# Layer 2 mixer: gates and C rows ahead of rotation, first pairs read by DVE, first score ahead of adding

## Chip, cores, metric

The program runs on 8 cores of one Trainium2 chip. Core c works on sequence c mod 4 of four, alone and with no exchange between cores; each sequence is worked on twice and four results are used. The time is the device time of the slowest core, in microseconds.

## What is computed

Four layers, each a mixer and a feed-forward half, over a sequence of 512 tokens with 128 channels. The change is in the mixer of layer 2: on one normed input an attention with 16 heads of 8 (4 key heads, RMS norm of queries and keys, rotation) and, beside it, a selective state scan with 128 channels and 128 states.

```python
q = (xa @ Wq).reshape(B, L, H, hd).transpose(0, 2, 1, 3)
...
q = rms(q, qn_w)
k = rms(k, kn_w)
...
q = q * cos + rotate_half(q) * sin
k = k * cos + rotate_half(k) * sin
...
dr, Bs, Cs = (xp[..., :R], xp[..., R:R + N], xp[..., R + N:])
sel = jax.nn.sigmoid((xn @ Wsel + bsel) * sel_gate)
xn = xn * sel
imp = jax.nn.sigmoid(xn @ Wimp + bimp)
delta = jax.nn.softplus(dr @ Wdt + bdt)
gate = jax.nn.sigmoid(xn @ Wg + bg)
xn = xn * gate
Bs = Bs * imp
Cs = Cs * imp
def step(h, inputs):
    dt, bt, ct, xt = inputs
    dA = jnp.exp(dt[:, :, None] * A)
    h = dA * h + dt[:, :, None] * bt[:, None, :] * xt[:, :, None]
    y = jnp.sum(h * ct[:, None, :], axis=-1)
    return (h, y)
```

The mixer's result is half the attention's projection plus half the scan's.

## The kernel before

Each half of a layer is a function that writes out one list of instructions for every engine; nothing reorders them, and engines meet at named counters (`wait_ge`). In `layer2_mixer` channels lie on the 128 partitions and the 512 tokens along them. A state n of all channels is one row of 512 columns, so the scan over the tokens is one scan instruction of DVE per row. The 128 states are worked on in 64 pairs.

**Setup.** PE projects q, k, v (L1273), then sel, dr, B and C (L1277 to L1280). DVE copies q, k, v out of PSUM (L1603), norms the heads (to L1620), rotates them (L1627 to L1635), and splits queries and keys into three bf16 parts (cast L1642, rest L1646), laid out with repeats into `q_split` and `k_split` (L1652), so that one bf16 product of depth 72 gives an accurate score. Then it counts `split_ready` and does the gates: xn times sel (L1661), delta (L1664, L1666), B and C times imp (L1670, L1671), xn times g (L1673). PE makes the projections for delta, imp and g in between (L1282, L1284, L1285), ACT the sigmoids (L1448, L1456, L1458) and the softplus (L1460, L1462). SP stores the gated B and C rows to DRAM (L1547), since a row has to be spread over all partitions: B's come back as `in_row`, two rows a load (L1553). C's rows come in two ways: DVE casts C into three bf16 parts (L1678, L1683, in place in `CT`, after waiting that the stores are done), which SP groups (L1559) for PE to spread into PSUM by a product with `three_hot` (`spread`, L1304); or as `out_row` from DRAM (L1566). At last DVE makes delta and u = delta times xn (L1688, L1691), counts `scan_inputs`, and copies the four turned key heads out of PSUM (L1697).

**A pair p.** ACT writes two rows of decays into PSUM (`decays`, L1472), when the scan before is done; POOL makes two input rows, in-row times u (`make_inputs`, L1525), three pairs ahead; DVE scans (`scan`, L1752), which gives two state rows. Each is multiplied by its C row: in pairs of the list `SHARED`, row 0 by DVE (`read_out`, L1763) with the row that PE spread, and row 1 by POOL with an out-row (L1537); in other pairs both by DVE, with two rows from PE in banks 3 and 4. PE adds both products onto a total (`add`, L1375) by products with the identity, one pair behind.

**Attention beside it.** A table gives each pair the attention tiles that start there: none in pairs 0 and 1 (`FIRST` is 2), then one and two in turn, 64 in all. For a tile PE makes a score (L1315) into bank 3, DVE its maximum (`highest`, L1704), and 18 tiles later PE and ACT make the exponentials. PE turns two query heads a pair (`turn_queries`, L1291), which ACT copies (L1477). A score waits until the maximum before it has been taken, the second tile of a pair therefore for the first. Within a pair DVE does the first maximum, its read-out, the second maximum, then the next scan.

Of the kernel before, what the change touches and what calls it, by code (L numbers as in the profile page):

```python
# [13 lines left out]
P = 128  # L14
# [1118 lines left out]
def layer2_mixer(nc, m):  # L1133
# [40 lines left out]
    with ExitStack() as ctx:  # L1174
# [9 lines left out]
        keys_copied, query_copied = L.counter("keys_copied"), L.counter("query_copied")  # L1184
# [71 lines left out]
        imp, gate_g = spent[0][:, 0, :], spent[0][:, 1, :]  # L1256
        hidden = spent[1][:, 0:FC, :]
        bank = m.bank
        y = xr
        att = xr  # L1260

        with nc.Block() as block:
            @block.tensor
            def _(pe):
# [92 lines left out]
                def spread_out(p):  # L1357
# [3 lines left out]
                    if p not in SHARED:  # L1361
                        pe.wait_ge(top_ready, TILES)
# [71 lines left out]
            def _(act):  # L1434
# [10 lines left out]
                root(1, ms[:, :])  # L1445
                root(2, msq[:, :])
                act.wait_ge(in_made, 1)
                nc.scalar.activation(sel[:, :], bank[5][:, :], ACT.Sigmoid, scale=col('sel_gate'), bias=sel_bias[:, :])\  # L1448
                    .then_inc(sel_ready, 1)
                act.wait_ge(in_made, 2)  # L1450
                nc.scalar.activation(drT[:, :], bank[2][0:R, :], ACT.Copy).then_inc(rows_copied, 1)
# [29 lines left out]
                copy_queries(0)  # L1481
                for p, step in enumerate(steps):
                    if p + 1 < PAIRS:
                        decays(p + 1)
                    if p:
                        copy_queries(p)
# [18 lines left out]
            def _(pool):  # L1505
# [12 lines left out]
                pool.wait_ge(scan_inputs, 1)  # L1518
                def make_inputs(p):
# [50 lines left out]
            def _(dve):  # L1570
# [52 lines left out]
                dve.drain()  # L1623
                half = HD // 2
# [1117 lines left out]
```

## Time and profile before

| what | value |
|---|---|
| median of 3 runs (lowest, highest) | 932.27 us (931.34, 933.11) |
| profiled execution, its own time | 935.7 us |
| its span, on the slowest core (6) | 933.7 us |
| spans of cores 0 to 7 | 923.6, 929.4, 932.2, 932.2, 922.0, 929.1, 933.7, 931.9 us |
| busy on core 6: PE, PE weight load, DVE, ACT, POOL | 61%, 33%, 71%, 45%, 31% |
| layer 2 mixer on core 6, q/k/v copies to end of the scan stage | 256.0 to 562.4 us |

Shares of busy time are means over stages with different limits. The timeline shows, for one core, when each instruction starts, how long it works, how long its engine was idle before it and what ended that. The clock (PEclk) is the TensorE clock that was granted, as a share of 2.4 GHz; 0.50 is its lower level, 1.2 GHz.

### The profile page before, as it was taken

The page shows a single profiled execution, that of the slowest core. Times are in us where ns is not written, and L with a number is a line of the kernel's source. Part 1 is how long each engine was busy: PE and PEld are TensorE (multiplying, and loading weights), DVE is VectorE, ACT ScalarE, POOL GpSimd, SP SyncE. Part 2 cuts the span into 40 slices and gives each one's busy share as a digit, 9 for nine tenths or more (in the row PEclk, how much of TensorE's full clock was granted, in tenths as well). Part 3 has the DMA queues.
Part 4 walks back from the last instruction along what each step waited for, and adds up shares of the span by engine and source line. Part 5 has one row for each costly group of instructions (what it writes and reads, how often), then busy time and mean ns, then how long its engine had stood idle before and what let it go on. Part 6 is the DMA issues. An engine that isn't in the chain of part 4 may idle for free. (4 is left out here: it accounts for less than half of the span.)

```text
span 933.7 us, 10151 instructions; the slowest of 8 cores (922.0 to 933.7 us)
## 1 busy us (share of the span) xinstructions
PE 571.2 (61%) x2675; PEld 309.4 (33%) x2685; DVE 667.6 (71%) x1963; ACT 423.3 (45%) x1072; POOL 289.3 (31%) x290
## 2 busy tenths in 40 slices
PE   4699779759443859797979867688951000000475
PEld 2467553239311313232323324445630000000264
DVE  4721346363485999999998892686758999999555
ACT  3343247513234525454545532365635666666012
POOL 0000000011005989897986760200005222210100
PEclk9789959959665998999998998677865555555565
DMA  8600050000009987877795630000000000000100
GB/s 232 182 13 2 18 162 1 1 1 1 1 22 194 244 210 171 196 170 176 178 191 123 153 51 0 1 0 1 1 1 1 1 1 1 0 1 1 45 1 12
DMA packets 27361, 64.47 MB, mean 69 GB/s; under 512 B 3740, under 2 KB 6696, under 8 KB 27176
## 3 DMA queue, kind: packets, MB, share of 16 engines
q1 hardware_dynamic: 27304, 63.83, 28.5%
q8 instruction: 22, 0.36, 0.2%
q14 instruction: 35, 0.29, 0.1%
HBM read 62.64 MB, written 0.79 MB: 68 GB/s over the span
## 5 line engine op out<-in xcount | busy, mean ns | idle before, releaser
L1525 POOL TENSOR_TENSOR L_W<-l2a_in_row,l2a_uT 128x512 f32<-128x512 f32 x128 | 160.7, 1280 | 43.6 <-DMA l2a_in_row<-l2a_row_store 43.6
L1752 DVE TENSOR_TENSOR_SCAN L_W<-psum,L_W 128x1024 f32<-128x1024 f32 (+1 forms) x82 | 147.1, 1813 | 15.2 <-ACT psum L1472 11.2
L1375 PE MATMUL psum<-l2a_products,ident 128*128 128x512 f32 x256 | 129.1, 629 | 2.7 <-POOL l2a_products L1537 2.3
L2255 ACT ACTIVATE l3a_ring<-l3a_pre 128x32 f32<-128x32 f32 x512 | 106.0, 232 | 49.4 <-DVE l3a_pre L2304 49.1
L2304 DVE TENSOR_TENSOR_SCAN l3a_pre<-psum,l3a_ring 128x64 f32<-128x64 f32 x512 | 121.2, 278 | 5.0 <-POOL l3a_ring L2265 0.8
L1472 ACT ACTIVATE psum<-l2a_deltaT,side_by_side 128x511 f32<-128x511 f32 x128 | 83.8, 683 | 87.9 <-DVE L_W L1752 87.9
L2241 PE MATMUL psum<-turned,l3a_xr 128*128 128x128 f32 x8 | 2.1, 441 | 157.7 <-DVE l3a_xr L2316 157.7
L1537 POOL TENSOR_TENSOR l2a_products<-L_W,l2a_out_row 128x512 f32<-128x512 f32 x53 | 67.3, 1269 | 49.2 <-DVE L_W L1752 44.2
L2265 POOL TENSOR_TENSOR l3a_ring<-l3a_x_in,side_by_side 128x256 f32<-128x256 f32 x64 | 39.1, 622 | 89.8 <-DVE l3a_pre L2304 78.9
L1375 PEld LDWEIGHTS psum<-l2a_products,ident 128*128 128x128 f32 x256 | 49.6, 201 | 49.3 <-issue 43.7
L1495 ACT ACTIVATE l2a_exps<-psum 128x512 f32<-128x512 f32 x64 | 38.2, 597 | 42.8 <-PE psum L1339 33.6
L1045 POOL CAST l1b_ones<-ones 128x128 bf16<-128x128 f32 x1 | 0.3, 290 | 184.3 <-SPq L954 184.3
L2241 PEld LDWEIGHTS psum<-turned,l3a_xr 128*128 128x128 f32 x8 | 1.8, 327 | 158.4 <-DVE l3a_xr L2316 158.4
L2295 DVE SCALAR_TENSOR_TENSOR l3a_scrap<-l3a_ring,l3a_c_sum 128x64 f32<-128x64 f32 x256 | 51.7, 202 | 0.2 <-ACT l3a_ring L2255 0.2
L1763 DVE TENSOR_TENSOR l2a_products<-L_W,psum 128x512 f32<-128x512 f32 (+1 forms) x64 | 49.4, 772 | 2.6 <-PE psum L1304 1.0
L1704 DVE TENSOR_REDUCE l2a_top<-psum 128x1 f32<-128x512 f32 x64 | 43.1, 673 | 6.0 <-PE psum L1315 5.9
L1315 PE MATMUL psum<-l2a_k_turned,l2a_q_turned 72*128 72x512 bf16 x64 | 25.7, 402 | 27.8 <-DVE l2a_top L1704 26.7
L1304 PE MATMUL psum<-l2a_grouped,l2a_three_hot 96*128 96x512 bf16 x75 | 28.6, 405 | 22.0 <-DVE l2a_products L1763 18.7
L668 DVE SCALAR_TENSOR_TENSOR l0b_y<-psum,l0b_gates,l0b_y 128x128 f32<-128x128 f32 x32 | 9.0, 345 | 44.2 <-PE psum L581 44.2
L837 ACT ACTIVATE l1a_weights<-psum 128x512 f32<-128x512 f32 x64 | 33.7, 601 | 9.1 <-PE psum L791 9.1
L619 ACT ACTIVATE l0b_hidden<-psum,cols 128x512 f32<-128x512 f32 x32 | 21.9, 687 | 30.2 <-PE psum L590 29.5
L218 ACT ACT_TABLE_LOAD x8 | 10.3, 1283 | 48.9 <-PEq L954 11.2
(556 smaller groups left out, 1197.5 us busy)
## 6 DMA issues: line engine op xcount, KB each, us to landing
l2a_in_row<-l2a_row_store SPq DMA_DIRECT2D x64, 512.0 KB, 4.7
l2a_out_row<-l2a_row_store SPq DMA_DIRECT2D x53, 256.0 KB, 4.7
side_by_side<-in_side_by_side_dram SPq DMA_DIRECT2D x1, 2321.0 KB
L_W<-in_L_ffn_W_dram SPq DMA_DIRECT2D x1, 2048.0 KB
L_W<-in_L_ffn_wi_dram SPq DMA_DIRECT2D x1, 2048.0 KB, 11.8
l0a_wmod<-in_L_wmod_dram SPq DMA_DIRECT2D x4, 384.0 KB, 8.2
l3b_mask<-_ffn_attention_mask_dram SPq DMA_DIRECT2D x1, 1024.0 KB, 6.6
turned<-in_turned_dram SPq DMA_DIRECT2D x1, 512.0 KB, 6.9
```

Of the source, the lines that this page charges most:

```text
L1375: ins = nc.tensor.matmul(total[:, :], m.ident[:, :], products[:, p % SUMMED, i, :], start=(p == 0 and i == 0), stop=(p == PAIRS - 1 and i ...
L1472: nc.scalar.activation(decay[:, i, 1:T], deltaT[:, 1:T], ACT.Exp, scale=w['L2_A'][:, n:n + 1]).then_inc(decay_ready, 1)
L1495: nc.scalar.activation(exps[:, u % SLOTS, :], shifted_bank[:, :], ACT.Exp, scale=float(HD ** -0.5))\
L1525: nc.gpsimd.tensor_tensor(inputs[:, n % INPUTS, :], in_row[:, p % LOADS_IN, n % 2, :], uT[:, :], ALU.mult)\
L1537: nc.gpsimd.tensor_tensor(products[:, p % SUMMED, 1, :], state[p % STATES][:, 1, :], out_row[:, k % ROWS_OUT, :], ALU.mult).then_inc(pool_ ...
L1704: nc.vector.reduce_max(top[:, j, h:h + 1], score_bank[:, :], axis=AX.X).then_inc(top_ready, 1)
L1752: nc.vector.tensor_tensor_scan(state[p % STATES][:, rows, :].rearrange(both), decay[:, rows, :].rearrange(both), inputs[:, at + rows.start ...
L1763: nc.vector.tensor_tensor(products[:, p % SUMMED, rows, :], state[p % STATES][:, rows, :], out_rows(p), ALU.mult).then_inc(read, 1)
L2255: nc.scalar.activation(ring[:, (t + 1) % RING, own, 0], pre[:, own, 1], ACT.Tanh).then_inc(step_done[c], 1)
L2265: nc.gpsimd.tensor_tensor(ring[:, t % RING:t % RING + BATCH, :, 1], bc(x_in[:, t:t + BATCH].unsqueeze(2), [P, BATCH, S]), bc(w['L3_Bm'][:, ...
L2295: nc.vector.scalar_tensor_tensor(out=scrap[:, t % 2, :], in0=ring[:, (t + 1) % RING, :, 0], scalar=1.0, in1=c_sum[:, :], op0=ALU.mult, op1 ...
L2304: nc.vector.tensor_tensor_scan(pre[:, own, :].rearrange(flat), decay[:, own, :].rearrange(flat), ring[:, t % RING, own, :].rearrange(flat) ...
```

## The change

Six edits, all in `layer2_mixer`.

1. ACT copies q, k and v out of PSUM, and copies dr ahead of sel's sigmoid.
2. DVE does the whole gates block, up to delta and u, right behind the norm of the heads; rotation, parts and layouts come after it. The rest of C's parts goes to a tile of its own, so the wait for the stores goes.
3. The first split part of queries and keys is laid out by ACT. ACT also copies the four turned keys.
4. Pairs 0 and 1 leave `SHARED`: DVE reads both rows. (The list had 53 pairs and has 51; pair 45 is in neither.)
5. PE makes the first score when pair 1 is read, ahead of the adding of pair 0. Pair 0 turns two query heads, not four, so each later pair's two come one pair later.
6. POOL waits for the splits before its first inputs.

```diff
-        begin = 0 if p == 0 else KV + 2 * (p - 1)
-        return range(min(KV + begin, QK), min(KV + (KV if p == 0 else begin + 2), QK))
+        return range(min(KV + 2 * p, QK), min(KV + 2 * p + 2, QK))
-    SHARED = [p for p in range(PAIRS) if p < busy or p % 5 in (1, 3)]
+    SHARED = [p for p in range(PAIRS) if FIRST <= p < busy or p > busy and p % 5 in (1, 3)]
...
             def _(pe):
+                pe.wait_ge(gates_ready, 2)
+                pe.wait_ge(scan_inputs, 1)
                 pe.wait_ge(split_ready, 1)
-                pe.wait_ge(abs_ready, 1)
-                pe.wait_ge(gates_ready, 2)
+                pe.wait_ge(first_parts_set, 1)
                 for i in range(KV):
                     turn(i)
-                pe.wait_ge(keys_copied, KV)
-                pe.wait_ge(scan_inputs, 1)
...
+                spread_out(0)
+                pe.wait_ge(keys_copied, KV)
                 turn_queries(0)
-                spread_out(0)
                 for p, step in enumerate(steps):
                     if step:
-                        if step[0] == 0:
-                            scores(0)
                         scores(step[0] + 1)
                         attend(step[0])
                     if p + 1 < PAIRS:
                         spread_out(p + 1)
+                    if p == FIRST - 1:
+                        pe.wait_ge(read, FIRST)
+                        scores(0)
...
             def _(act):
                 root(1, ms[:, :])
+                act.wait_ge(qkv_made, 1)
+                for k in range(2):
+                    nc.scalar.activation(qkv[:, 2 * k:2 * k + 2, :], bank[k][:, 0:384].rearrange("p (j c) -> p j c", j=2), ACT.Copy)\
+                        .then_inc(qkv_ready, 1)
                 root(2, msq[:, :])
...
                 decays(0)
-                copy_queries(0)
+                act.wait_ge(first_parts_ready, 1)
+                nc.scalar.activation(block_of(k_split, 0), repeated(k_part, 0, NT * KV), ACT.Copy)
+                nc.scalar.activation(block_of(q_split, 0), repeated(q_part, 0, NT * H), ACT.Copy).then_inc(first_parts_set, 1)
+                for i in range(KV):
+                    act.wait_ge(parts_turned, i + 1)
+                    nc.scalar.activation(k_turned[0:USED, i, :], key_bank[i][0:USED, :], ACT.Copy).then_inc(keys_copied, 1)
...
             def _(pool):
                 pool.wait_ge(scan_inputs, 1)
+                pool.wait_ge(split_ready, 1)
...
             def _(dve):
-                dve.wait_ge(qkv_made, 1)
-                for k in range(2):
-                    nc.vector.tensor_copy(qkv[:, 2 * k:2 * k + 2, :], bank[k][:, 0:384].rearrange("p (j c) -> p j c", j=2))
-                dve.drain()
+                dve.wait_ge(qkv_ready, 2)
...
                 for k in range(PARTS):
-                    nc.vector.tensor_copy(parts[:, k, :], CT[:, :])
-                    dve.drain()
-                    if k == 0:
-                        dve.wait_ge(rows_stored, 32)
+                    nc.vector.tensor_copy(parts[:, k, :], CT[:, :] if k == 0 else rest_of_C[:, :])
+                    dve.drain()
                     if k < PARTS - 1:
-                        nc.vector.tensor_tensor(CT[:, :], CT[:, :], parts[:, k, :], ALU.subtract)
+                        nc.vector.tensor_tensor(rest_of_C[:, :], CT[:, :] if k == 0 else rest_of_C[:, :], parts[:, k, :], ALU.subtract)
                         dve.drain()
```

DVE's list in the setup, before, around the end of the splits (`L_W` holds, among others, the tiles sel, imp, B and C):

```order
L1652 COPY l2a_q_split<-l2a_q_part 128x64x24
L1652 COPY l2a_k_split<-l2a_k_part 128x48x8
L1655 COPY l2a_v_ones<-l2a_qkv 128x16x8
L1661 TENSOR_TENSOR l2a_xnT<-l2a_xnT,L_W 128x512
L1664 TENSOR_SCALAR l2a_deltaT<-psum,cols 128x512
L1666 SCALAR_TENSOR_TENSOR L_W<-l2a_deltaT 128x512
L1670 TENSOR_TENSOR L_W<-L_W 128x512
L1671 TENSOR_TENSOR L_W<-L_W 128x512
```

And now, from the last norm of the heads on:

```order
L1634 TENSOR_TENSOR l2a_qkv<-l2a_qkv,repeated 128x4x128
L1634 TENSOR_TENSOR l2a_qkv<-l2a_qkv,repeated 128x4x32
L1640 TENSOR_TENSOR l2a_xnT<-l2a_xnT,L_W 128x512
L1643 TENSOR_SCALAR l2a_deltaT<-psum,cols 128x512
L1645 SCALAR_TENSOR_TENSOR L_W<-l2a_deltaT 128x512
L1649 TENSOR_TENSOR L_W<-L_W 128x512
L1650 TENSOR_TENSOR L_W<-L_W 128x512
```

The gates (L1661, now L1640) have moved from behind the v copy to right behind the norm. Now, around the end of the gates block:

```order
L1657 CAST l2a_parts<-l2a_products 128x512
L1665 SCALAR_TENSOR_TENSOR l2a_deltaT<-l2a_deltaT,L_W 128x512
L1668 TENSOR_TENSOR l2a_uT<-l2a_deltaT,l2a_xnT 128x512
L1674 TENSOR_TENSOR L_W<-l2a_qkv,rope 128x320
L1675 TENSOR_TENSOR L_W<-l2a_qkv,rope 128x320
L1677 TENSOR_TENSOR l2a_rot<-L_W 128x80x4
```

The rotation (L1627, now L1674), which followed the norm, stands behind u.

PE's list from the turned keys on, before (`l2a_k_split` rows turn keys, `l2a_q_split` rows queries, `three_hot` rows spread C, `products` rows add, `k_turned` with `q_turned` is a score):

```order
L1291 MATMUL psum<-l2a_identb,l2a_k_split 72x128 x16
L1291 MATMUL psum<-l2a_identb,l2a_q_split 72x128 x16
L1304 MATMUL psum<-l2a_grouped,l2a_three_hot 128x512 x3
L1291 MATMUL psum<-l2a_identb,l2a_q_split 72x128 x8
L1375 MATMUL psum<-l2a_products,ident 128x512 x2
L1315 MATMUL psum<-l2a_k_turned,l2a_q_turned 128x512 x2
L1304 MATMUL psum<-l2a_grouped,l2a_three_hot 128x512
L1291 MATMUL psum<-l2a_identb,l2a_q_split 72x128 x8
```

And now:

```order
L1299 MATMUL psum<-l2a_identb,l2a_k_split 72x128 x16
L1311 MATMUL psum<-l2a_grouped,l2a_three_hot 128x512 x2
L1299 MATMUL psum<-l2a_identb,l2a_q_split 72x128 x8
L1311 MATMUL psum<-l2a_grouped,l2a_three_hot 128x512 x3
L1322 MATMUL psum<-l2a_k_turned,l2a_q_turned 128x512
L1299 MATMUL psum<-l2a_identb,l2a_q_split 72x128 x8
L1382 MATMUL psum<-l2a_products,ident 128x512 x2
L1322 MATMUL psum<-l2a_k_turned,l2a_q_turned 128x512
L1311 MATMUL psum<-l2a_grouped,l2a_three_hot 128x512
L1299 MATMUL psum<-l2a_identb,l2a_q_split 72x128 x8
```

The first score was behind the adding of pair 0; it is now ahead of it, with two query heads turned in between, and two addings stand between the second score and the third.

ACT's list at the start of the pairs, before (`deltaT` rows are decays):

```order
L1464 ACTIVATE psum<-ones 128x2
L1472 ACT_TABLE_LOAD
L1472 ACTIVATE psum<-l2a_deltaT,side_by_side 128x511 x2
L1477 ACTIVATE l2a_q_turned<-psum 72x512 x4
L1472 ACTIVATE psum<-l2a_deltaT,side_by_side 128x511 x4
```

And now:

```order
L1484 ACT_TABLE_LOAD
L1484 ACTIVATE psum<-l2a_deltaT,side_by_side 128x511 x2
L1494 ACTIVATE l2a_k_split<-l2a_k_part 128x48x8
L1495 ACTIVATE l2a_q_split<-l2a_q_part 128x64x24
L1498 ACTIVATE l2a_k_turned<-psum 72x512 x4
L1484 ACTIVATE psum<-l2a_deltaT,side_by_side 128x511 x2
L1489 ACTIVATE l2a_q_turned<-psum 72x512 x2
```

Between the decays of pair 0 and those of pair 1 stand the first split part and the four keys; two query heads have moved behind the latter.

## Rows read from the trace of the kernel before

**Rows 1.** Windows: setup, and fifth scan to end of scan stage; busy us (instructions), PEclk, DMA.
```profile
256.00:287.76 31.76, 13.30 (x46) 5.77 (x45) 24.28 (x50) 13.48 (x20) 2.60 (x3) 0.61 0.27 72
...
307.31:562.40 255.09, 208.43 (x693) 76.98 (x703) 235.04 (x236) 122.26 (x196) 208.27 (x168) 0.95 0.73 166
```

**Rows 2.** Timeline, DVE in the setup: start us, us, engine, line, operation, [idle before <-releaser].
```profile
262.03 0.49 DVE L1627 TENSOR_TENSOR L_W<-l2a_qkv,rope 128x320 f32<-128x320 f32 x1
...
265.45 0.22 DVE L1642 CAST l2a_k_part<-l2a_rot 128x128 bf16<-128x128 f32 x1
...
268.94 0.56 DVE L1652 COPY l2a_q_split<-l2a_q_part 128x1536 bf16<-128x1536 bf16 x1
...
271.28 0.69 DVE L1661 TENSOR_TENSOR l2a_xnT<-l2a_xnT,L_W 128x512 f32<-128x512 f32 x1 [0.19 <-issue]
...
274.92 0.69 DVE L1670 TENSOR_TENSOR L_W<-L_W 128x512 f32<-128x512 f32 x1 [1.34 <-ACT L_W L1456]
...
276.56 0.69 DVE L1673 TENSOR_TENSOR l2a_xnT<-l2a_xnT,L_W 128x512 f32<-128x512 f32 x1 [0.34 <-ACT L_W L1458]
...
278.39 0.69 DVE L1683 TENSOR_TENSOR L_W<-L_W,l2a_parts 128x512 f32<-128x512 f32 x1 [0.63 <-DMA l2a_row_store<-L_W]
...
282.54 2.48 DVE L1697 CAST l2a_k_turned<-psum 72x512 bf16<-72x512 f32 x4
...
287.76 2.29 DVE L1752 TENSOR_TENSOR_SCAN L_W<-psum,L_W 128x1024 f32<-128x1024 f32 x1 [2.74 <-POOL L_W L1525]
```

**Rows 3.** Timeline of the same stretch, the other engines.
```profile
260.72 0.78 ACT L1448 ACTIVATE L_W<-psum,l2a_sel_bias,cols 128x512 f32<-128x512 f32 x1
...
262.03 1.12 PE L1282 MATMUL psum<-L_W,L_Wdt 64*128 64x512 f32 x2 [1.72 <-ACT L_W L1451]
...
272.02 2.08 PE L1284 MATMUL psum<-l2a_xnT,side_by_side 128*128 128x512 f32 x2 [8.87 <-DVE l2a_xnT L1661]
...
275.64 0.93 SPq L1547 DMA_DIRECT2D l2a_row_store<-L_W  x2
...
285.16 7.42 POOL L1525 TENSOR_TENSOR L_W<-l2a_in_row,l2a_uT 128x512 f32<-128x512 f32 x6 [43.63 <-DMA l2a_in_row<-l2a_row_store]
...
290.34 0.61 PE L1304 MATMUL psum<-l2a_grouped,l2a_three_hot 96*128 96x512 bf16 x1 [2.81 <-DMA l2a_grouped<-l2a_parts]
```

**Rows 4.** Timeline of the first pairs, to the fifth scan.
```profile
295.40 2.29 DVE L1752 TENSOR_TENSOR_SCAN L_W<-psum,L_W 128x1024 f32<-128x1024 f32 x1 [0.74 <-ACT psum L1472]
...
297.11 1.26 POOL L1537 TENSOR_TENSOR l2a_products<-L_W,l2a_out_row 128x512 f32<-128x512 f32 x1 [4.53 <-DMA l2a_out_row<-l2a_row_store]
...
298.52 2.04 PE L1375 MATMUL psum<-l2a_products,ident 128*128 128x512 f32 x2 [2.34 <-POOL l2a_products L1537]
...
299.50 2.38 PE L1375 MATMUL psum<-l2a_products,ident 128*128 128x512 f32 x3
...
302.13 0.69 DVE L1704 TENSOR_REDUCE l2a_top<-psum 128x1 f32<-128x512 f32 x1 [4.44 <-PE psum L1315]
...
303.34 2.28 DVE L1752 TENSOR_TENSOR_SCAN L_W<-psum,L_W 128x1024 f32<-128x1024 f32 x1
...
304.15 1.94 PE L1375 MATMUL psum<-l2a_products,ident 128*128 128x512 f32 x4
...
307.31 2.28 DVE L1752 TENSOR_TENSOR_SCAN L_W<-psum,L_W 128x1024 f32<-128x1024 f32 x1
```

**Rows 5.** Prices: a two-row read (timeline), and ACT's bf16 layout (groups by shape).
```profile
555.10 1.22 DVE L1763 TENSOR_TENSOR l2a_products<-L_W,psum 128x1024 f32<-128x1024 f32 x1
...
L828 ACT ACTIVATE l1a_k_split<-l1a_k_part 128x768 bf16<-128x768 bf16 x3 | 2.3, 832 | 3.4 <-DVEq L874 3.4
```

**Rows 6.** Windows of one us: the granted clock in two places.
```profile
263.00:264.00 1.00, 0.15 (x1) 0.00 (x0) 0.93 (x3) 0.00 (x0) 0.00 (x0) 0.91 0.00 0
...
301.00:302.00 1.00, 1.00 (x3) 0.15 (x1) 0.00 (x0) 0.00 (x0) 0.81 (x1) 0.82 1.14 195
```

**Rows 7.** Window of core 0, from its fifth scan to the same instruction.
```profile
304.48:559.40 254.92, 209.29 (x693) 77.18 (x703) 234.13 (x236) 122.10 (x196) 207.58 (x167) 0.95 0.64 166
```

More of the change, by code:

```diff
@@ L1256, in layer2_mixer @@
         imp, gate_g = spent[0][:, 0, :], spent[0][:, 1, :]
+        rest_of_C = products[:, SUMMED - 1, 1, :]
         hidden = spent[1][:, 0:FC, :]
@@ L1260, in layer2_mixer, with block_of, repeated @@
         att = xr
+        def block_of(split, i):
+            blocks = split[:, :, :].rearrange("p x (a c d) -> p x a c d", a=PARTS, c=PARTS)
+            return blocks[:, :, i, :, :] if split is q_split else blocks[:, :, :, i, :]
+        def repeated(part, i, heads_in):
+            return bc(part[:, i, :].rearrange("p (x d) -> p x d", d=HD).unsqueeze(2), [P, heads_in, PARTS, HD])
         with nc.Block() as block:
@@ L1360, in spread_out @@
                         pe.wait_ge(read, p)
-                    if p not in SHARED:
+                    if p >= busy and p not in SHARED:
                         pe.wait_ge(top_ready, TILES)
@@ L1623, in _ @@
                 dve.drain()
+                dve.wait_ge(sel_ready, 1)
+                dve.wait_ge(in_made, 4)
+                nc.vector.tensor_tensor(xnT[:, :], xnT[:, :], sel[:, :], ALU.mult).then_inc(sel_used, 1)
+                dve.drain()
+                dve.wait_ge(gates_made, 1)
+                nc.vector.tensor_scalar(deltaT[:, :], bank[6][:, :], col('bdt'), None, ALU.add)
+                dve.drain()
+                nc.vector.scalar_tensor_tensor(out=softplus[:, :], in0=deltaT[:, :], scalar=-1.0, in1=deltaT[:, :],
+                                               op0=ALU.mult, op1=ALU.max).then_inc(abs_ready, 1)
+                dve.wait_ge(rows_copied, 3)
+                dve.wait_ge(gates_ready, 1)
+                nc.vector.tensor_tensor(BT[:, :], BT[:, :], imp, ALU.mult).then_inc(rows_gated, 1)
+                nc.vector.tensor_tensor(CT[:, :], CT[:, :], imp, ALU.mult).then_inc(rows_gated, 1)
+                dve.wait_ge(gates_ready, 2)
+                nc.vector.tensor_tensor(xnT[:, :], xnT[:, :], gate_g, ALU.mult)
+                dve.drain()
+                for k in range(PARTS):
+                    nc.vector.tensor_copy(parts[:, k, :], CT[:, :] if k == 0 else rest_of_C[:, :])
+                    dve.drain()
+                    if k < PARTS - 1:
+                        nc.vector.tensor_tensor(rest_of_C[:, :], CT[:, :] if k == 0 else rest_of_C[:, :], parts[:, k, :], ALU.subtract)
+                        dve.drain()
+                dve.sem_inc(rows_split, 1)
+                dve.wait_ge(log_ready, 1)
+                nc.vector.scalar_tensor_tensor(out=deltaT[:, :], in0=deltaT[:, :], scalar=0.0, in1=softplus[:, :],
+                                               op0=ALU.max, op1=ALU.add)
+                dve.drain()
+                nc.vector.tensor_tensor(uT[:, :], deltaT[:, :], xnT[:, :], ALU.mult)
+                dve.drain()
+                dve.sem_inc(scan_inputs, 1)
                 half = HD // 2
@@ L1643, in _ @@
                     dve.drain()
+                    if i == 0:
+                        dve.sem_inc(first_parts_ready, 1)
                     if i < PARTS - 1:
@@ L1647, in _ @@
                         dve.drain()
[L1648 removed]
+                for i in range(1, PARTS):
                     for split, part, heads_in in ((q_split, q_part, NT * H), (k_split, k_part, NT * KV)):
[L1650 to L1653 removed]
+                        nc.vector.tensor_copy(block_of(split, i), repeated(part, i, heads_in))
                 dve.wait_ge(constants_ready, 1)
```

46 lines of the change are left out of this document (5 added, 41 removed).

## Prediction

> **What bounds the kernel now.** The busy shares of the page, in the table above, come first: no engine is near the whole span, not even DVE, so the bound changes from stage to stage and the stage of the change has to be read by itself. The view of busy time by stretch, on the slowest core [rows 1], cuts layer 2's mixer. In the setup, 31.76 us from the q/k/v copies to the first scan, DVE works 24.28 us and PE runs at a mean granted clock of 0.61. In the 255.09 us from the fifth scan to the end of the scan stage DVE works 235.04 us and PE has 0.95.
>
> The timeline of the setup [rows 2] shows DVE walking one chain: rotation from 262.03, the splits, then from 271.28 the gates, B and C rows, delta and u, at 282.54 the key copies, and at 287.76 the first scan, after 2.74 us of waiting for POOL. The other engines' rows [rows 3] say why POOL is late: the rows are stored at 275.64, and its first product starts at 285.16, on a row read back from DRAM. So DVE's order sets when the rows leave, the rows set POOL, and POOL sets the first scan. In the first pairs [rows 4] DVE's longest hole is 4.44 us before the first maximum at 302.13: PE has the adding of pair 0 ahead of the first score, and that adding waited for a POOL product, which waited 4.53 us for an out-row (297.11).
>
> Does a gain ahead of the fifth scan reach the end? Core 0 starts that scan at 304.48, 2.83 us ahead of core 6's 307.31, and needs 254.92 us from there to the same instruction [rows 7], against 255.09 [rows 1]. The stage neither absorbs an earlier start nor adds to it. So I count up to the fifth scan, on core 6.
>
> **The change, part by part.**
>
> *q/k/v copies to ACT.* Two PSUM copies leave DVE for ACT, which is idle there; the nearest ACT row lays 768 columns in 0.832 us [rows 5], and two copies of 384 are those columns with one start more, about 1.1 us. DVE's own two copies were no shorter: they stood between 256.0, where the setup's stretch begins, and the first step of the norm 1.1 us later. 0, between -0.2 and +0.2.
>
> *Gates ahead of rotation.* DVE starts them at about 262.05, where rotation began, if sel is there. Sel was there at 261.5 (260.72 and 0.78). ACT now makes the dr copy ahead of it, 512 columns, so less than the 0.832 us of 768: sel comes at 262.0 to 262.3, and DVE loses 0 to 0.3 us; I take 0. PE's imp projection then starts at 262.8. The granted clock is 0.91 of full even from 263 to 264 [rows 6], so I price it by the full-level row at 262.03, 1.12 us, instead of 2.08 us at 272.02 [rows 3]. It was 3.64 us from the first gate step (271.28) to the B product (274.92), which waited for imp: now 0.96 less, 2.68, so the B product starts at 264.7 and ends at 265.4. From there it was 1.64 us to the gate step (276.56), 0.34 of them a wait for g [rows 2]; g is there in time now, so the step starts at 266.05. From it to the key copies it was 276.56 to 282.54, 5.98 us, with a 0.63 us wait for the stores in it; the rest of C now goes to a tile of its own and that wait goes: 5.35 us. The scan's inputs are set at 271.4, where they were set at 282.5. If PE has fallen to its half level, 1.2 GHz, when it makes g, g comes up to 0.96 us later, of which 0.7 are not covered by the two products: a loss of 0 to 0.7; I take 0, as g's projection follows imp's without a pause.
>
> *Rotation and splits behind them.* They took 262.03 to 271.28, 9.25 us. The first split part goes to ACT, one of three pairs of copies; its larger copy takes 0.56 us, and a third of all from 268.94 to 271.28 is 0.78 [rows 2]. I take 0.65: 8.6 us are left, and DVE is through at 280.0. The key copies (2.48 us) leave DVE too. ACT may begin its part when the first casts are done, 3.6 us into this work (265.45 and 0.22), at 275.1. The nearest ACT row lays 128x768 in 0.832 us [rows 5], so 1536 and 384 columns need at most 2.5 us: ready at 277.6, 2.4 us before DVE. PE waits for both, so ACT's part costs 0 under that cover and, without it, what it is late.
>
> By that row ACT needs about three times DVE's time for such a copy. The Trainium skill (ScalarE: Activation LUTs, Rules for kernel authors) gives simple element work to VectorE, up to about 3 times faster in bf16, and the trace's ratio agrees; by that rule the split stays on DVE and the sum below is 0.65 us smaller.
>
> *Rows and POOL.* The stores leave with the B product, at 265.4 instead of 275.64, 10.2 us earlier. Behind them on SP come four in-rows, twelve grouped pieces and the later rows in the same order. The first in-row lands at 285.16 - 10.2 = 274.9, the first group at 290.34 - 10.2 = 280.1. POOL has a new wait, for the splits: behind it stand its input products and, through them, the scans. So POOL starts at 280.0, 5.1 us after its data, and the first scan comes as before 2.60 us after POOL's start: 282.6 instead of 287.76, **-5.2 us**.
>
> *First two pairs read by DVE.* Two out-row loads and two POOL products go; DVE's read of two rows takes 1.22 us instead of 0.69, PE spreads two rows. The price is 2 x 0.53 us, hidden: between scans of these pairs DVE waits for ACT's decays anyway. From the first scan at 287.76 to the third at 295.40 it was 7.64 us, 3.8 a pair, of which the scan is 2.29, so 1.5 us are open. Without the cover it would cost 1.1 us. The third scan starts at 282.6 + 7.6 = 290.2.
>
> *First score ahead of adding.* PE may start it after the second pair is read, at 290.0, does one spread first (0.61 us) and ends it at about 291.2. DVE comes off its third scan at 292.5 and waits no more. First maximum at 292.5 instead of 302.13, fourth scan at 294.2 (held by decays) instead of 303.34: **-9.1 us** so far.
>
> *What is late next.* PE is. Between the second score and the third it has both addings that stood ahead of the first. Query turns end at 292.3. The first adding took from 298.52 to 301.88, 3.36 us, with the clock rising in it [rows 4, 6]; I take that, between 1.94 (304.15, full level, 2.4 GHz) and 3.9 (half level throughout, estimated as twice that). Then second score and spread 0.8, turns 0.6, second adding 1.94, third score 0.4: 299.4. The maximum (0.69) lets the fifth scan start at 300.2, where without PE it were 298.2: 2.0 us given back.
>
> Sum: 307.31 - 300.2 = **7.1 us** less. The profiled execution took 935.7 us (span 933.7), 0.37% over the median of 932.27; from the median, **925.2 us**. Its bounds: 1.4 us more with a full clock in the first adding; less by 0.5 for the first adding, 1.4 for a second one like the first, and 0.7 for g. That is a gain of 4.5 to 8.5 us.
>
> **The rivals.** (a) *PE stays at half level through both addings* and g is late: gain 4.5, 927.8 us. For it: before, the clock rose only after PE had worked without a pause from 298.5 to 301.2. Against: PE now works from 290.0 on.
>
> (b) *The rows are late.* Earlier rows meet other cores' transfers; one out-row kept POOL 4.53 us. The in-rows have 5.1 us of cover, but the first group only 3.6: PE must have spread pair 0 (1.2 us) by 284.9. A group 4 to 8 us late delays the first read, and the scans behind it, by 0.4 to 4.4 us: gain about 4, 928.3 us.
>
> (c) *Slower: PE as the bound of the first pairs.* If the clock stays at 0.50, a pair needs on PE one adding 3.9, a spread 0.61, one and a half scores 0.9 and turns about 1.1, 6.5 us, against 4.0 from 303.34 to 307.31. The gain falls from 4.5 by 2.5 us a pair: it is gone after two more pairs, and with four more the time is 932.3 - 4.5 + 10 = 937.8 us. Against it: that much work is just what was followed by full clock at 302 [rows 6].
>
> (d) *ACT as the bound.* If its copies take three times the rows, split and keys end about 285 and hold the second pair's decays and scan, as they stand ahead of them on ACT. It decides from about 2.3 us beyond the rows on; gain about 6, 926.3 us. The Trainium skill's rule above (ScalarE: Activation LUTs) is the one that this would bear out.
>
> (e) *The gain is lost later in the mixer*, if something there ends at a time of its own: 932.3 us. The equal stretches of two cores speak against it [rows 7].
>
> **How the numbers follow.** What a measurement of this kernel tells from no change is about 0.2%, 1.9 us. Forecast (gain 5.8 to 8.5): 64%. (a) 12%, (b) 11%, (c) 4%, (d) 2%, (e) 5%, a larger gain 2%. Faster by over 0.2%: 0.64 + 0.12 + 0.11 + 0.02 + 0.02 = 0.91; the same 0.05; slower 0.04. The range takes in the forecast's 923.8 with 0.8 us for the spread of the runs below, and (a) and (b) above: 923.0 to 928.6.
>
> **What would show it.** In the new profile, against the q/k/v projection's end: stores about 9.4 us behind it; no wait of DVE for the stores; DVE idle only some 2.6 us ahead of the first scan, released by POOL; imp's projection near 1.1 us; no idle before the first maximum, and a hole of 1 to 3 us before the third, released by PE; fifth scan 44 us after the projection instead of 51.3. I am wrong if POOL's first product waits for a row, if the maximum still waits for an adding of pair 0, or if PE's clock is 0.50 past the sixth scan.

## The result, and the profile after

The changed kernel takes 922.36 us (median; 920.41 the lowest), the kernel before 932.56 in runs beside it: a ratio of 0.9888, with a 95% interval of 0.987 to 0.9907. By that ratio the gain is 10.4 us (8.7 to 12.1); the medians differ by 10.2. The ratio leaves out two of the six runs, in which four cores had a lower granted clock and the time was 935 us. The prediction said 925.2 us, 923.0 to 928.6: the direction was right and the gain too small, and the time lies below the range. Its profiled execution took 921.55 us, span 919.8 us on core 3; core 6, on which the prediction counted, has 914.6.

Two windows of core 6 answer to [rows 1]: from the q/k/v copies to the fifth scan, and from there to the end of the scan stage.

```profile
254.89:297.30 42.41, 20.33 (x72) 8.72 (x71) 34.62 (x52) 24.69 (x38) 18.09 (x15) 0.67 0.54 148
297.30:550.80 253.50, 208.56 (x711) 77.05 (x711) 233.11 (x236) 123.28 (x198) 204.83 (x165) 0.96 0.56 165
```

The first was 51.31 us and is 42.41, 8.9 less where 7.1 were forecast. The second was 255.09 and is 253.50, 1.6 less where nothing was.

The timeline of the setup on core 6 answers to [rows 2, 3]; the q/k/v copies begin at 254.89.

```profile
260.79 0.69 DVE L1640 TENSOR_TENSOR l2a_xnT<-l2a_xnT,L_W 128x512 f32<-128x512 f32 x1
261.54 1.13 PE L1292 MATMUL psum<-l2a_xnT,side_by_side 128*128 128x512 f32 x2 [1.33 <-DVE l2a_xnT L1640]
...
263.49 0.69 DVE L1649 TENSOR_TENSOR L_W<-L_W 128x512 f32<-128x512 f32 x1 [0.40 <-ACT L_W L1468]
...
264.21 0.94 SPq L1564 DMA_DIRECT2D l2a_row_store<-L_W  x2
...
270.12 0.49 DVE L1674 TENSOR_TENSOR L_W<-l2a_qkv,rope 128x320 f32<-128x320 f32 x1
...
274.25 1.47 ACT L1495 ACTIVATE l2a_q_split<-l2a_q_part 128x1536 bf16<-128x1536 bf16 x1
...
278.75 6.18 POOL L1542 TENSOR_TENSOR L_W<-l2a_in_row,l2a_uT 128x512 f32<-128x512 f32 x5 [38.34 <-DVEq L1702]
...
281.33 2.29 DVE L1759 TENSOR_TENSOR_SCAN L_W<-psum,L_W 128x1024 f32<-128x1024 f32 x1 [2.75 <-POOL L_W L1542]
```

Against 254.89 the stores leave at 9.3 us, rotation begins at 15.2, POOL at 23.9, released by DVE's splits and not by a row, and the first scan at 26.4 (forecast 9.4, 15.4, 24.0 and 26.6). The imp projection takes 1.13 us, the full-level price. ACT's larger split copy takes 1.47 us and is done 2.9 us before DVE's part.

The timeline of the first pairs, same core, answers to [rows 4], and two windows of one us to [rows 6].

```profile
289.09 0.63 PE L1322 MATMUL psum<-l2a_k_turned,l2a_q_turned 72*128 72x512 bf16 x1
...
290.37 3.41 PE L1382 MATMUL psum<-l2a_products,ident 128*128 128x512 f32 x4
291.05 0.67 DVE L1711 TENSOR_REDUCE l2a_top<-psum 128x1 f32<-128x512 f32 x1
...
292.60 2.29 DVE L1759 TENSOR_TENSOR_SCAN L_W<-psum,L_W 128x1024 f32<-128x1024 f32 x1 [0.29 <-ACT psum L1484]
293.62 0.38 PE L1322 MATMUL psum<-l2a_k_turned,l2a_q_turned 72*128 72x512 bf16 x1
293.84 0.38 PE L1311 MATMUL psum<-l2a_grouped,l2a_three_hot 96*128 96x512 bf16 x1
294.06 0.61 PE L1299 MATMUL psum<-l2a_identb,l2a_q_split 128*72 128x128 bf16 x8
294.50 1.94 PE L1382 MATMUL psum<-l2a_products,ident 128*128 128x512 f32 x4
...
296.27 0.38 PE L1322 MATMUL psum<-l2a_k_turned,l2a_q_turned 72*128 72x512 bf16 x1
...
296.69 0.69 DVE L1711 TENSOR_REDUCE l2a_top<-psum 128x1 f32<-128x512 f32 x1 [0.63 <-PE psum L1322]
297.30 2.28 DVE L1759 TENSOR_TENSOR_SCAN L_W<-psum,L_W 128x1024 f32<-128x1024 f32 x1
```

```profile
292.00:293.00 1.00, 1.00 (x2) 0.34 (x1) 0.71 (x2) 0.47 (x1) 1.00 (x2) 0.50 1.10 389
...
294.00:295.00 1.00, 1.00 (x11) 0.70 (x10) 1.00 (x2) 0.52 (x2) 0.95 (x1) 1.00 1.15 166
```

No idle time stands before the first maximum (291.05); the hole before the third is 0.63 us (1.17 on core 3), released by PE. The first adding ran mostly at 0.50 of full clock (1.2 GHz), the second at full clock (2.4 GHz), after PE had worked from 288.69 without a pause.

The rest of the gain sits in one pair. The distances between one scan's start and the next are equal in both kernels on core 6, up to 0.15 us, for all pairs from the fifth to the 46th scan but one: from the thirteenth to the next it was 9.11 us (347.39 less 338.28) and is 7.25 (335.65 less 328.40). That is 1.9 us, of which small differences elsewhere take 0.3 back. The timeline of the kernel before, core 6, DVE and POOL:

```profile
338.28 2.28 DVE L1752 TENSOR_TENSOR_SCAN L_W<-psum,L_W 128x1024 f32<-128x1024 f32 x1
...
341.82 3.91 DVE L1713 TENSOR_SCALAR l2a_top<-l2a_top 128x16 f32<-128x16 f32 x1
341.99 1.25 POOL L1537 TENSOR_TENSOR l2a_products<-L_W,l2a_out_row 128x512 f32<-128x512 f32 x1
343.21 2.49 POOL L1525 TENSOR_TENSOR L_W<-l2a_in_row,l2a_uT 128x512 f32<-128x512 f32 x2
...
347.39 2.29 DVE L1752 TENSOR_TENSOR_SCAN L_W<-psum,L_W 128x1024 f32<-128x1024 f32 x1 [0.31 <-issue]
```

And after:

```profile
328.40 2.28 DVE L1759 TENSOR_TENSOR_SCAN L_W<-psum,L_W 128x1024 f32<-128x1024 f32 x1
...
331.95 0.17 DVE L1720 TENSOR_SCALAR l2a_top<-l2a_top 128x16 f32<-128x16 f32 x1
331.98 2.51 POOL L1542 TENSOR_TENSOR L_W<-l2a_in_row,l2a_uT 128x512 f32<-128x512 f32 x2
332.20 1.12 DVE L1724 CAST l2a_shift<-l2a_top 128x16 bf16<-128x16 f32 x1
333.40 1.13 DVE L1727 TENSOR_TENSOR l2a_top<-l2a_top,l2a_shift 128x16 f32<-128x16 f32 x1
334.60 0.20 DVE L1724 CAST l2a_shift<-l2a_top 128x16 bf16<-128x16 f32 x1
...
335.65 2.29 DVE L1759 TENSOR_TENSOR_SCAN L_W<-psum,L_W 128x1024 f32<-128x1024 f32 x1 [0.31 <-issue]
```

Every fourth head DVE splits 16 maxima into parts: six instructions of 128x16 (L1713 to L1720, now L1720 to L1727), about 0.2 us each when POOL rests. Beside a working POOL they end when POOL's end: the one of 3.91 us at 345.73, POOL at 345.70. POOL was behind there: its product begins 1.4 us after its scan has ended (341.99 against 340.56), where now it begins 0.1 us after. Between the fifth and the thirteenth scan POOL has no idle time at all on seven cores of the kernel before, and 1.1 to 1.7 us on every core of the changed one.

Behind the mixer nothing was changed. There four cores of the profiled execution before took 371 to 372 us where the others took 364; now all take 364 to 366. That is why the two profiles differ by more than the medians do.

### The profile page after: what moved, and what is told of

The parts are those of the page before. It is cut to its first block and busy times, and to the rows that moved or that the text cites. A ratio compares the mean times of both kernels' runs of the same rounds, so it can differ in the third digit from the quotient of the medians.

```text
span 919.8 us, 10160 instructions; the slowest of 8 cores (912.7 to 919.8 us)
## 1 busy us (share of the span) xinstructions
PE 561.6 (61%) x2687; PEld 303.2 (33%) x2687; DVE 663.3 (72%) x1955; ACT 427.9 (47%) x1080; POOL 287.6 (31%) x288
## 5 line engine op out<-in xcount | busy, mean ns | idle before, releaser
L1554 POOL TENSOR_TENSOR l2a_products<-L_W,l2a_out_row 128x512 f32<-128x512 f32 x51 | 64.8, 1271 | 47.2 <-DVE L_W L1759 45.7
```

Of the source, the lines that this page charges most:

```text
L1554: nc.gpsimd.tensor_tensor(products[:, p % SUMMED, 1, :], state[p % STATES][:, 1, :], out_row[:, k % ROWS_OUT, :], ALU.mult).then_inc(pool_ ...
```

## The experiments

Theory 1: the reorder of the setup is worth the 5 us of the first scan, the first score's place the rest. Theory 2: POOL, when it is behind, holds up DVE's small instructions, and this is the gain that was not forecast. The rivals were luck of the clock, and a POOL late by its own start. One table has the times of all runs. Median and ratio (95% interval) are against runs of the kernel before; the other columns are means over the eight cores of the profiled execution, in us: first and fifth scan from the start of the q/k/v copies, the stage from the fifth scan to its end, and the sum of the last two, the mixer.

| kernel | median | ratio | first | fifth | stage | mixer |
|---|---|---|---|---|---|---|
| before | 932.56 | 1 | 31.7 | 50.7 | 254.9 | 305.7 |
| changed | 922.36 | 0.9888 (0.987 to 0.9907) | 26.5 | 42.6 | 253.7 | 296.3 |
| setup alone | 922.57 | 0.991 (0.9878 to 0.9943) | 26.7 | 43.8 | 253.9 | 297.7 |
| reads and score alone | 929.62 | 0.9973 (0.9957 to 0.9989) | 30.8 | 48.6 | 253.8 | 302.4 |
| POOL reads first pairs | 922.69 | 0.990 (0.9883 to 0.9917) | 26.5 | 42.2 | 253.8 | 296.1 |
| score behind | 922.08 | 0.9895 (0.9877 to 0.9913) | 26.6 | 44.3 | 253.6 | 297.9 |
| POOL without wait | 926.0 | 0.9947 (0.9935 to 0.996) | 32.0 | 48.3 | 253.7 | 302.1 |
| adding two late | 926.72 | 0.9945 (0.9931 to 0.9958) | 26.6 | 43.3 | 255.2 | 298.5 |
| split on DVE | 921.95 | 0.9895 (0.9881 to 0.991) | 27.1 | 42.9 | 253.5 | 296.4 |
| POOL behind | 925.95 | 0.9945 (0.9926 to 0.9963) | 26.4 | 42.6 | 257.1 | 299.7 |
| POOL waits for maxima | 911.69 | 0.9788 (0.9775 to 0.9802) | 26.5 | 42.7 | 243.6 | 286.2 |
| before, POOL waits | 922.8 | 0.9902 (0.9882 to 0.9923) | 30.6 | 49.9 | 245.1 | 295.0 |
| first inputs on DVE | 911.29 | 0.9779 (0.9766 to 0.9793) | 25.3 | 41.5 | 243.7 | 285.2 |

Each ratio is against runs of the kernel before beside it. The medians are uncertain by 1 to 3 us and follow the slowest core, which also depends on when each core enters the mixer; differences of 1 to 2 us are read from the last four columns.

**Setup alone** (edit 4 and the score's place of edit 5 undone; the two query heads a pair stay).

```diff
-    SHARED = [p for p in range(PAIRS) if FIRST <= p < busy or p > busy and p % 5 in (1, 3)]
+    SHARED = [p for p in range(PAIRS) if p < busy or p % 5 in (1, 3)]
...
                     if step:
+                        if step[0] == 0:
+                            scores(0)
                         scores(step[0] + 1)
...
-                    if p == FIRST - 1:
-                        pe.wait_ge(read, FIRST)
-                        scores(0)
```

> The changed kernel with edits 4 and 5 undone: pairs 0 and 1 are shared with POOL again, and the first score stands behind the adding of pair 0; edits 1, 2, 3 and 6 stay. Theory (the setup is worth 5.2 us, score and reads the rest): first scan 26.5 us after the q/k/v projection as in the changed kernel, a hole of DVE of 2 to 5 us ahead of the first maximum, released by PE, fifth scan about 46 us after the projection (51.3 before, 43.0 changed), and, as POOL has its two products again, some 8 to 9 us from the twelfth to the thirteenth scan: 5 to 6 us faster than before, ratio 0.994. Rival (the size of the gain is a matter of the clock after the mixer, and of luck): the mixer is 7 to 10 us shorter in this kernel too, or the total doesn't follow the mixer. Rival (the gain of the reorder is taken back by the wait for the adding): fifth scan at 50 to 51 us, ratio 0.999.

The first scan came as expected, the fifth at 43.8 instead of 46, and the thirteenth pair took 7.3 us, not 8 to 9. The timeline of core 1 shows the first pairs:

```profile
287.62 1.28 POOL L1553 TENSOR_TENSOR l2a_products<-L_W,l2a_out_row 128x512 f32<-128x512 f32 x1
...
290.91 3.73 PE L1382 MATMUL psum<-l2a_products,ident 128*128 128x512 f32 x4
...
294.43 0.62 PE L1322 MATMUL psum<-l2a_k_turned,l2a_q_turned 72*128 72x512 bf16 x1
...
295.09 0.69 DVE L1710 TENSOR_REDUCE l2a_top<-psum 128x1 f32<-128x512 f32 x1 [2.46 <-PE psum L1322]
```

POOL's first product waits for no out-row, where it waited 4.53 us before [rows 4]. So the earlier stores bring more than the first scan's 5 us: 6.9 us at the fifth, since the rows behind them come in time too. The mixer is 8.0 us shorter, so theory 1 gave the setup too little. A mixer as short as that was also named as the sign of luck of the clock; but the gain stands at the rows: 6.9 us up to the fifth scan, and 1.0 behind it, where the thirteenth pair is short. The hole before the first maximum is 2.46 us here and 1.29 to 2.47 on the eight cores, where the kernel before has 1.96 to 4.44.

**Reads and score alone** (the kernel before with edit 4 and the score's place of edit 5).

```diff
-    SHARED = [p for p in range(PAIRS) if p < busy or p % 5 in (1, 3)]
+    SHARED = [p for p in range(PAIRS) if FIRST <= p < busy or p > busy and p % 5 in (1, 3)]
...
-                    if p not in SHARED:
+                    if p >= busy and p not in SHARED:
...
-                        if step[0] == 0:
-                            scores(0)
                         scores(step[0] + 1)
...
+                    if p == FIRST - 1:
+                        pe.wait_ge(read, FIRST)
+                        scores(0)
```

> The kernel before with edits 4 and 5 alone: DVE reads both rows of pairs 0 and 1, the first score stands ahead of the adding of pair 0; the setup is as before. Theory: first scan 31.8 us after the projection as before, no hole ahead of the first maximum, but one of 1 to 3 us ahead of the third; fifth scan 47.5 to 48.5 us after the projection, so 3 to 4 us gained there, and 1.1 to 1.5 us more between the twelfth and the thirteenth scan, since POOL has two products fewer: 4 to 5.5 us faster, ratio 0.995. The parts then add up: this and the setup alone make the whole change. Rival (POOL's backlog at the thirteenth scan comes from its late start, not from its products): the twelfth and thirteenth scans stay 8 to 9 us apart, 3 to 4 us faster.

2.1 us are gained at the fifth scan, less than expected: with the late stores it is now the grouped pieces that are late. On core 4:

```profile
293.45 1.03 PE L1304 MATMUL psum<-l2a_grouped,l2a_three_hot 96*128 96x512 bf16 x2 [3.09 <-DMA l2a_grouped<-l2a_parts]
294.59 1.22 DVE L1764 TENSOR_TENSOR l2a_products<-L_W,psum 128x1024 f32<-128x1024 f32 x1 [3.30 <-PE psum L1304]
```

The stage is 1.1 us shorter, the thirteenth pair 7.25 to 7.30 us. Alone, the parts gain 6.9 and 2.1 us at the fifth scan, together 8.1, so they don't quite add up.

**POOL reads first pairs** (edit 4 undone).

```diff
-    SHARED = [p for p in range(PAIRS) if FIRST <= p < busy or p > busy and p % 5 in (1, 3)]
+    SHARED = [p for p in range(PAIRS) if p < busy or p % 5 in (1, 3)]
```

> The changed kernel with edit 4 alone undone: POOL makes one product each of pairs 0 and 1 again, 53 in all instead of 51. Theory (a POOL that is behind holds up DVE's small instructions between the twelfth and the thirteenth scan): fifth scan within 1 us of the changed kernel's 43.0 after the projection, and 8 to 9 us from the twelfth to the thirteenth scan instead of 7.3, with one of DVE's 128x16 instructions at 2 to 4 us: 1 to 2.5 us slower than the changed kernel, ratio to before 0.990 to 0.992. Rival (the stretch depends on the stage's start, not on POOL's count): 7.3 us there, time within 0.5 us of the changed kernel.

A miss: the thirteenth pair took 7.28 us, and nothing is slower. With rows in time edit 4 is worth nothing here. In this form theory 2 falls: POOL's number of products does not decide. What this kernel, the setup alone and the reads and score alone have in common against the kernel before is that POOL was held little or not at all by a late out-row and has caught up by the thirteenth scan. Core 1 of the kernel before agrees: its POOL was held too (3.38 us), but its DVE was later (fifth scan at 54.8 us), so that POOL had caught up by then, and the pair took 7.30 us.

**Score behind** (edit 5 undone in part).

```diff
                     if step:
+                        if step[0] == 0:
+                            scores(0)
                         scores(step[0] + 1)
...
-                    if p == FIRST - 1:
-                        pe.wait_ge(read, FIRST)
-                        scores(0)
```

> The changed kernel with edit 5 undone in part: the first score stands behind the adding of pair 0. Theory (the score's place is worth what PE's adding at half clock takes, less the hole that it opened ahead of the third maximum): a hole of 3 to 4.5 us ahead of the first maximum, released by PE, none ahead of the third, fifth scan 45.3 to 46.5 us after the projection, 2.3 to 3.5 us slower than the changed kernel, ratio to before 0.992. Rival (PE is not what holds DVE there): no more than 0.5 us slower.

The hole before the first maximum is back (2.86 us on core 4) and the fifth scan is 1.7 us later, not 2.3 to 3.5; the fourth is 2.5 us later (40.3 against 37.8 us, means). The median doesn't show it.

**POOL without wait** (edit 6 undone).

```diff
                 pool.wait_ge(scan_inputs, 1)
-                pool.wait_ge(split_ready, 1)
```

> The changed kernel with edit 6 undone: POOL makes its first inputs as soon as the first in-row is back, about 275 where the changed kernel's POOL starts at 281.87. Theory (POOL and DVE hold each other up when both work on SBUF, as at the thirteenth scan of before): DVE's rotation and splits, 6.5 us after 275, are stretched by POOL's six or more instructions of 1.25 us, the splits are done 2 to 7 us later than 281.7, and the first scan, which now waits for DVE alone, comes between 0 and 5 us later than in the changed kernel: time 922 to 927. Rival (edit 6 only costs): DVE's steps keep their durations, the first scan comes 2.5 us earlier, of which PE's addings leave about 1: time 920 to 921.5.

The theory held, the first scan a little beyond its 0 to 5 us. The timeline of core 2:

```profile
276.62 0.48 DVE L1679 TENSOR_TENSOR L_W<-l2a_qkv,rope 128x320 f32<-128x320 f32 x1
276.92 11.15 POOL L1541 TENSOR_TENSOR L_W<-l2a_in_row,l2a_uT 128x512 f32<-128x512 f32 x8 [31.97 <-DMA l2a_in_row<-l2a_row_store]
277.18 1.43 DVE L1681 TENSOR_TENSOR l2a_rot<-L_W 128x320 f32<-128x320 f32 x1
278.68 1.36 DVE L1688 CAST l2a_q_part<-l2a_rot 128x512 bf16<-128x512 f32 x1
279.95 1.31 DVE L1688 CAST l2a_k_part<-l2a_rot 128x128 bf16<-128x128 f32 x1
...
288.89 0.43 DVE L1688 CAST l2a_q_part<-l2a_rot 128x512 bf16<-128x512 f32 x1
```

Once POOL works, each of DVE's rotation and split instructions takes about as long as one of POOL's, whatever its size: the casts 1.36 and 1.31 us, 0.43 and 0.22 when alone (the last row, and [rows 2]). The first scan is 5.5 us later. So edit 6, of which the prediction said only that POOL then starts behind the splits, carries the setup's whole gain at the first scan (32.0 us without it, 31.7 in the kernel before).

**POOL behind** (three products more).

```diff
+                        if p in (5, 7, 9):
+                            nc.gpsimd.tensor_tensor(products[:, p % SUMMED, 1, :], state[p % STATES][:, 1, :], out_row[:, k % ROWS_OUT, :],
+                                                    ALU.mult)
+                            pool.drain()
```

> The changed kernel, in which POOL repeats its product of pairs 5, 7 and 9 (three instructions of 1.26 us that change nothing). Theory (a POOL that is some us behind and works without a pause holds up DVE's 128x16 instructions in the pair of the thirteenth scan): fifth scan as in the changed kernel, then 8.3 to 9.1 us from the thirteenth scan to the next instead of 7.3, with one 128x16 instruction at 2.5 to 4 us that ends with POOL's third in a row, the other spacings unchanged: 1 to 1.8 us longer from the fifth scan to the end. Rival (that spacing has to do with the time at which the stage starts): 7.3 us as in the changed kernel, and the same time.

The one pair grew to 10.4 to 10.8 us, and the stage by 3.4, more than the 1 to 1.8 expected; the other spacings stayed. Core 5:

```profile
335.87 2.57 POOL L1542 TENSOR_TENSOR L_W<-l2a_in_row,l2a_uT 128x512 f32<-128x512 f32 x2
...
336.55 5.58 DVE L1724 TENSOR_SCALAR l2a_top<-l2a_top 128x16 f32<-128x16 f32 x1
338.36 1.30 POOL L1558 TENSOR_TENSOR l2a_products<-L_W,l2a_out_row 128x512 f32<-128x512 f32 x1
339.58 2.52 POOL L1542 TENSOR_TENSOR L_W<-l2a_in_row,l2a_uT 128x512 f32<-128x512 f32 x2
```

One instruction of 128x16 takes 5.58 us, until POOL first pauses. A backlog of POOL at this pair is enough to lengthen it, as in the kernel before.

**POOL waits for maxima** (the changed kernel and one wait).

```diff
+                    for t in steps[p]:
+                        if t < TILES and t % SET == SET - 1:
+                            pool.wait_ge(shift_ready, t // SET + 1)
                     if p + 3 < PAIRS:
                         make_inputs(p + 3)
```

> The changed kernel, in which POOL, in the four pairs where DVE splits the maxima into parts (six instructions of 128x16), waits for them before it makes its next inputs. Theory (what lengthens those six instructions is POOL at work beside them): they take 0.17 to 0.20 us each save the first, the four pairs take 5.4 to 6 us instead of 7.27, 7.56, 7.57 and 9.22, POOL makes up the pause in the idle 3.5 us that it has behind each: 6 to 8 us off the stage, time 914 to 916. Rival (they are long for a reason of DVE's own, or POOL's pause comes back as late inputs): the pairs keep their length, or the scans behind them wait for POOL, and the time is 922 or more.

The theory held, and beyond its range: 911.69 us. On core 6:

```profile
332.72 0.17 DVE L1723 TENSOR_SCALAR l2a_top<-l2a_top 128x16 f32<-128x16 f32 x1
332.97 0.20 DVE L1727 CAST l2a_shift<-l2a_top 128x16 bf16<-128x16 f32 x1
...
334.04 0.20 DVE L1727 CAST l2a_shift<-l2a_top 128x16 bf16<-128x16 f32 x1
334.35 2.51 POOL L1542 TENSOR_TENSOR L_W<-l2a_in_row,l2a_uT 128x512 f32<-128x512 f32 x2 [1.55 <-DVEq L1728]
334.55 2.29 DVE L1762 TENSOR_TENSOR_SCAN L_W<-psum,L_W 128x1024 f32<-128x1024 f32 x1 [0.31 <-issue]
```

POOL pauses for 1.55 us and loses nothing by it. The four pairs take 5.38, 6.05, 6.00 and 5.38 us (core 7), against 7.27, 7.56, 7.57 and 9.22 (core 3 of the changed kernel): 8.8 of the stage's 10.1 us. The other 1.3 are the sum of changes in other spacings, from 0.9 us shorter to 0.6 longer (means over the cores); their cause was not followed.

**Before, POOL waits** (the same lines in the kernel before).

> The kernel before with the one wait alone that made the changed kernel 10 to 11 us shorter: in the four pairs where DVE splits the maxima, POOL makes its next inputs after them. Theory (POOL at work beside DVE's 128x16 instructions is all that sets those pairs' length, in the kernel before too): up to the fifth scan as before, 51 us after the projection; the four pairs take 5.4, 6.0, 6.0 and 5.4 us instead of 8.3 to 9.1, 7.58, 7.57 and 9.21; 10.5 to 12.5 us off the stage, time 919.5 to 922. It then also says that the 1.1 to 1.5 us that the change gained between the fifth scan and the end lay in the first of these pairs. Rival (in the kernel before POOL is too far behind to afford the pause): scans wait for inputs behind the first pair, gain 6 us or less.

9.8 us off the stage, a little under the expectation: in the first of the four pairs POOL is still behind on six cores, and its product touches the first small instruction there (5.6 to 6.0 us, 5.4 on the other two). The median, 922.8 us, lies just above the 922 expected. With the wait in both kernels their fifth scans differ by 7.2 us, and their stages by 1.5 us still. By the expectation, all that the change gained in the stage lay in the first of the four pairs; with the wait only 0.4 us of the difference does, and what makes the other 1.1 is open.

**Adding two late**, to take away the hole before the third maximum.

```diff
-                        add(p - 1)
+                        if p >= 2:
+                            add(p - 2 if p <= LATE else p - 1)
+                        if p == LATE:
+                            add(p - 1)
```

> The changed kernel with the adding two pairs behind instead of one, up to pair 50. Theory (PE's adding between the second and the third score is what is left of the hole): the hole of 1.2 us ahead of the third maximum goes, fifth scan 41.7 us after the projection instead of 42.5 to 43.0, 0.5 to 1.2 us off the mixer; the rest of the stage keeps its 253.5 to 254 us. Rival (the product buffers, four, then hold DVE or POOL, which wait until a pair is added): the stage grows by more than the hole, 1 us or more slower.

It failed: on core 4 the first adding takes 3.73 us at the lower clock (0.50) one pair later too, and the hole stands there, as DVE's row of core 4 says:

```profile
302.25 0.69 DVE L1715 TENSOR_REDUCE l2a_top<-psum 128x1 f32<-128x512 f32 x1 [1.75 <-PE psum L1323]
```

The stage is 1.5 us longer beside. One spacing grew, by 1.7 us (mean over the cores): where the edit ends (`LATE`), PE does two addings in one pair, and DVE's product waits for the spread behind them. Core 4 again:

```profile
514.27 1.22 DVE L1774 TENSOR_TENSOR l2a_products<-L_W,psum 128x1024 f32<-128x1024 f32 x1 [1.91 <-PE psum L1312]
```

**Split on DVE** (ACT's two copies removed, DVE's loop from 0).

```diff
-                for i in range(1, PARTS):
+                for i in range(PARTS):
```

> The changed kernel, with the first split part laid out by DVE as before (half of edit 3 undone). Theory (ACT's two copies are hidden, DVE's two are on the path): two more copies of 0.56 and 0.25 us, of which some 0.65 us count, first scan 26.2 us after DVE's first step of the norm instead of 25.55, fifth scan 42.2 instead of 41.5: 0.6 to 0.8 us longer up to the fifth scan. Rival (the slower engine costs: PE waits for ACT's part): no later, or earlier.

The first scan is 0.5 us later (27.06 against 26.53), near the 0.65 expected, the fifth only 0.3, the mixer the same. The Trainium skill (ScalarE: Activation LUTs, Rules for kernel authors) gives simple element work to VectorE. The trace agrees in speed, 1.47 us against 0.56 for the larger of these copies, and the rule decides nothing here, as ACT was idle.

**First inputs on DVE**, on top of POOL's wait for the maxima.

```diff
-                pool.wait_ge(split_ready, 1)
+                pool.wait_ge(input_ready, 2)
...
+                dve.wait_ge(in_loaded[0], 16)
+                for n in range(2):
+                    nc.vector.tensor_tensor(inputs[:, n, :], in_row[:, 0, n, :], uT[:, :], ALU.mult).then_inc(input_ready, 1)
                 scan(0)
```

> The changed kernel with POOL's waits for the four splits of the maxima, and with the two input rows of pair 0 made by DVE, behind its own splits; POOL waits for them and starts with pair 1. Theory (DVE's 2.77 us of waiting for POOL's two products of 1.25 us become two products of 0.69 us of its own): first scan about 1.2 us earlier, 24.3 us after the first step of the norm, all scans behind it too, since POOL and PE are ahead there; time about 910.5, against 911.7 without. Rival (POOL's later start for pairs 1 and 2, or PE's chain of keys and queries, holds the second or the third scan): the first scan comes earlier and the fifth does not.

The first and the fifth scan come about 1.2 us earlier, the mixer is 1.0 us shorter, and the median is not to be told from the one without.

## Why the prediction was off

**First scan, −5.2: right.** On core 6 it came 5.3 us earlier, along the steps named (gates, imp, stores, splits, POOL). That POOL's new wait is what keeps DVE's splits at their price was not seen; without it the gain at the first scan is nil. That the splits could be priced by the rows before was so far luck.

**First score, −9.1 at the fourth scan: right in sum, wrong in its parts.** Measured 9.6 (47.34 to 37.71). The prediction put 5.2 us of it to the setup and 3.9 to the score's place. With the score left behind the adding the fourth scan of core 6 comes at 40.30 us: 7.0 are the setup's, because the rows are in time behind earlier stores and shorten the same hole, and 2.6 the score's place. That the two errors largely cancel is luck. The reads by DVE are worth nothing.

**What is late next, 2.0 given back: the term that was mis-sized.** On core 6 it was 0.7 (9.6 less 8.9). The price of the first adding was right (3.41 for 3.36). But the durations of PE's rows were laid end to end, 0.8 + 0.6 + 1.94 us for score, spread, turns and second adding, where they follow at 0.22, 0.22, 0.44 and 1.77 us, 2.65 in all; and the same sum made the adding start at 36.3 us, where it was 35.5.

**A rigid stage from the fifth scan on: the step that failed.** The prediction put this term at nothing, because cores 0 and 6 needed equal times there. Two equal stretches were taken for a law. POOL was behind on both, and their equality was partly chance: the pair at the thirteenth scan took 8.28 us on core 0 and 9.11 on core 6, and other pairs made up for it. Core 1, whose POOL had caught up, needed 253.2 us in the same trace. The stage does depend on how far POOL is behind when it begins, and it became 1.6 us shorter on core 6. With that term alone right, the prediction's range would have taken in the result.

Together 10.5 us on core 6 (8.9 and 1.6) for 7.1. The mean of the mixers fell by 9.4 us, and by 9.0 to 10.4 on the four cores with the longest spans before; the medians by 10.2. A larger gain than forecast, to which the prediction gave 2%, is what came. Of the rivals, slow clock in both addings, late rows, PE as the bound and ACT as the bound did not come, nor a loss later in the mixer.

## What to carry to other kernels

Count PE from start to start, not by durations laid end to end. Look for small instructions whose duration equals another engine's: one wait that kept POOL still for 1.5 us in four places was worth as much as this whole change. When a reorder makes transfers early, follow every later wait for the same data, not only the first.

## What was not expected of the hardware

DVE instructions with all their operands in SBUF waited for POOL, and those that read PSUM did not: one of 128x16 took 0.17 to 0.20 us alone, 1.12 beside one POOL instruction, 3.91 until the third in a row had ended and 5.58 across five, while maxima and reads from PSUM kept 0.67 and 0.68 us beside the same POOL. The Trainium skill (SBUF — State Buffer, Who interferes with whom) calls the port pair of the two an exclusive lock, held for the whole instruction, where the second to come is blocked until the first is done. The 1.12 us agree, but 3.91 and 5.58 us are longer than any one instruction of POOL's (about 1.3 us), so here one that came second was passed over until POOL paused. It was the TENSOR_SCALAR, the first of the six, each time; casts and TENSOR_TENSORs waited for one of POOL's instructions. Whether the operation or the moment decides was not tested.
